# The input projection over two PSUM banks, its short half on two row groups, and the head transpose moved to another bank

### Which function is being tuned?

```python
ada = silu(c) @ W_ada + b_ada                    # c: (16, 1, 144)
shift_msa, scale_msa, gate_msa, shift_mlp, scale_mlp, gate_mlp = split(ada, 6)
h = layernorm(x) * (1 + scale_msa) + shift_msa   # x: (16, 128, 144)
q, k, v = split(h @ W_qkv + b_qkv, 3)            # W_qkv: (144, 432); 16 heads of 9
o = softmax(q * 9 ** -0.5 @ k.T) @ v             # by sequence and head
x = x + gate_msa * (o @ W_proj + b_proj)
x = x + gate_mlp * (gelu(modulated(layernorm(x)) @ W_fc1 + b_fc1) @ W_fc2 + b_fc2)
U, _ = qr(P)                                     # P: (144, 64)
R = expm(A(silu(c) @ W.T + b))                   # A: 64 x 64 skew matrices, one per sequence
x = x + (x @ U @ R - x @ U) @ U.T
```

### What does the change do?

Four things are changed. For sequences 4 to 15 the projection's 432 columns are written as two halves of 216, into banks 4 and 5; the long half (128 features) runs as two matmuls, and the short half (16 features and the bias) as two matmuls on two row groups of 32, with the second copy of its rows of weights at partitions 32 to 63. For that the columns of the weights lie as v, q, k, the input's short transpose is done by two matmuls that write partitions 0 to 31 and 32 to 63, and the replicated modulation (`mod2r`) is made in iteration 2 and for all four kinds. For the other sequences the short half is cut from 128 rows to 32. The normalized heads of all but the last two sequences are transposed into columns 256 to 511 of bank 6, where the output projection then writes, ahead of the generator's stage; ScalarE copies them ahead of the generator's evacuations.

```diff
+        def head_T(b):
+            bk, at = (6, 256) if b < B - 2 else (5, 0)
+            return bank[bk][:, at:at + 128], bank[bk][0:C2, at + 128:at + 256]
+        APART = 4
+        HALF = 3 * C // 2
+        ORDERS = ((slice(C, 3 * C), slice(0, 2 * C)), (slice(0, C), slice(2 * C, 3 * C)))
+        def in_two(b):
+            return within(b, APART, B - 1)
...
+            sp.wait_ge(k_pad, 1)
+            to, of = slice(HALF, 3 * C), slice(HALF - C, 2 * C)
+            sp.dma_start(wqkv2[32:32 + C2, to], W_qkv[C1:C, of]).then_inc(s_ldr, 16)
+            sp.dma_start(wqkv2[32 + C2:32 + K2, to], b_qkv[of].rearrange("(a n) -> a n", a=1)).then_inc(s_ldr, 16)
...
-            act.dma_start(wqkv1[:, :], W_qkv[0:C1, :]).then_inc(s_ldq, 16)
+            for to, of in ORDERS:
+                act.dma_start(wqkv1[:, to], W_qkv[0:C1, of]).then_inc(s_ldq, 16)
             act.wait_ge(k_pad, 1)
-            act.dma_start(wqkv2[0:C2, :], W_qkv[C1:C, :]).then_inc(s_ldq, 16)
-            act.dma_start(wqkv2[C2:K2, :], b_qkv.rearrange("(a n) -> a n", a=1)).then_inc(s_ldq, 16)
+            for to, of in ORDERS:
+                act.dma_start(wqkv2[0:C2, to], W_qkv[C1:C, of]).then_inc(s_ldq, 16)
+                act.dma_start(wqkv2[C2:K2, to], b_qkv[of].rearrange("(a n) -> a n", a=1)).then_inc(s_ldq, 16)
...
-                for t, m, n in ((hT1[:, :], mod1, C1), (hT2[0:C2, :], mod2, C2)):
-                    nc.scalar.activation(t, bank[4][0:n, (0 if n == C1 else 128):(128 if n == C1 else 256)], ACT.Identity,
-                                         bias=m[:, 0, b:b + 1], scale=m[:, 1, b:b + 1]).then_inc(s_hT, 1)
+                n, m = (64, mod2r) if in_two(b) else (C2, mod2)
+                nc.scalar.activation(hT1[:, :], bank[4][:, 0:128], ACT.Identity,
+                                     bias=mod1[:, 0, b:b + 1], scale=mod1[:, 1, b:b + 1]).then_inc(s_hT, 1)
+                nc.scalar.activation(hT2[0:n, :], bank[4][0:n, 128:256], ACT.Identity,
+                                     bias=m[0:n, 0, b:b + 1], scale=m[0:n, 1, b:b + 1]).then_inc(s_hT, 1)
...
+                if closing(b):
+                    normalized_copied(b - 2)
                 if power(b):
                     evacuated((N1, N2, N3)[b - POWER], 5, s_Np, b - POWER + 1, s_N)
                 if squaring(b):
                     evacuated(Xm, 5, s_Xp, b - SQUARE + 1, s_X)
                     evacuated(Ym, 4, s_Xp, b - SQUARE + 1, s_Y)
-                if closing(b):
-                    normalized_copied(b - 2)
...
-            def any_and_replicas(b):
+            def replicas(b):
+                pe.wait_ge(s_QT, b + 2)
+                pe.wait_ge(s_rep, 1)
+                pe.wait_ge(s_mod, 8)
+                mm(bank[4][:, 32:32 + 4 * B], rep[:, :, :].rearrange("p a n -> p (a n)"),
+                   mod2[:, :, :].rearrange("p k b -> p (k b)"), start=True, stop=True).then_inc(s_repP, 1)
+            def any_scaled(b):
...
+                if b == ENTRIES:
+                    replicas(b)
...
                 pe.transpose(bank[4][:, 0:128], xn[:, 0:C1], ident[:, :])
-                pe.transpose(bank[4][0:C2, 128:256], xn[:, C1:C], ident[:, :]).then_inc(s_xnT, 1)
+                if in_two(b):
+                    for r in range(2):
+                        ins = mm(bank[4][32 * r:32 * r + 32, 128:256], xn[:, C1:C1 + 32], ident[:, :], start=True, stop=True)
+                    ins.then_inc(s_xnT, 1)
+                else:
+                    pe.transpose(bank[4][0:C2, 128:256], xn[:, C1:C], ident[:, :]).then_inc(s_xnT, 1)
...
-                mm(bank[4][:, 0:3 * C], hT1[:, :], wqkv1[:, :], start=True, stop=False)
-                mm(bank[4][:, 0:3 * C], hT2[:, :], wqkv2[:, :], start=False, stop=True).then_inc(s_qkv, 1)
+                if not in_two(b):
+                    mm(bank[4][:, 0:3 * C], hT1[:, :], wqkv1[:, :], start=True, stop=False)
+                    mm(bank[4][:, 0:3 * C], hT2[0:32, :], wqkv2[0:32, :], start=False, stop=True).then_inc(s_qkv, 1)
+                    return
+                pe.wait_ge(s_QM, b - 1)
+                if b == APART:
+                    pe.wait_ge(s_ldr, 16 * 2)
+                own = (bank[4][:, 0:HALF], bank[5][:, C:C + HALF])
+                for r in range(2):
+                    mm(own[r], hT1[:, :], wqkv1[:, HALF * r:HALF * r + HALF], start=True, stop=False)
+                for r in range(2):
+                    rows = slice(32 * r, 32 * r + 32)
+                    ins = mm(own[r], hT2[rows, :], wqkv2[rows, HALF * r:HALF * r + HALF], start=False, stop=True)
+                ins.then_inc(s_qkv, 1)
...
-                pe.transpose(bank[5][:, 0:128], ON[:, 0:C1], ident[:, :])
-                pe.transpose(bank[5][0:C2, 128:256], ON[:, C1:C], ident[:, :]).then_inc(s_OnT, 1)
+                main, rest = head_T(b)
+                pe.transpose(main, ON[:, 0:C1], ident[:, :])
+                pe.transpose(rest, ON[:, C1:C], ident[:, :]).then_inc(s_OnT, 1)
...
+                if closing(b):
+                    normalized_T(b - 2)
                 if not 0 <= b < ENTRIES:
                     generator_stage(b)
                 step(b, 2)
                 if 0 <= b < ENTRIES:
                     generator_stage(b)
-                if closing(b):
-                    bank5_read(b)
-                    normalized_T(b - 2)
                 if weighing(b):
                     scores_T(b - 1, 1)
                 step(b, 3, projection if closing(b) else None)
                 if scoring(b):
-                    if closing(b):
-                        pe.wait_ge(s_oT, 2 * b - 2)
-                    else:
-                        bank5_read(b)
+                    bank5_read(b)
                     queries_again_T(b)
...
-            pe.wait_ge(s_ldq, 48)
+            pe.wait_ge(s_ldq, 96)
```

More of the change, by code:

```diff
@@ L84, in adaln_block_then_rotation @@
     WK = NSK // WP
-    N_ID, N_FILL, N_STACK = 8, 14, 4
+    N_ID, N_FILL, N_STACK = 8, 15, 4
     VS, VO = 48, 16
@@ L140, in adaln_block_then_rotation @@
         rstd = sb("rstd", [128, B])
-        xn = sb("xn", [128, C])
+        xn = sb("xn", [128, C1 + 32])
         hT1, hT2 = sb("hT1", [C1, 128]), sb("hT2", [128, 128])
@@ L158, in adaln_block_then_rotation @@
         hT2q = [sb(f"hT2q{p}", [128, 512]) for p in range(2)]
-        rep, onerow, mod2r = sb("rep", [C2, FK, 32]), sb("onerow", [128, 1]), sb("mod2r", [128, 2, B])
+        rep, onerow, mod2r = sb("rep", [C2, FK, 32]), sb("onerow", [128, 1]), sb("mod2r", [128, 4, B])
         gT = [sb(f"gT{p}", [128, FK, 512]) for p in range(2)]
@@ L192, in adaln_block_then_rotation @@
         flag = sb("flag", [1, 2], I32)
+        s_ldr = sem("s_ldr")
         s_ldc, s_lda, s_ldb, s_ldq, s_ldp, s_ldm, s_ldP = (
@@ L518, in modulated @@
                 wait(act, s_qkv, b)
-                for t, m, n in ((hT1[:, :], mod1, C1), (hT2[0:C2, :], mod2, C2)):
-                    nc.scalar.activation(t, bank[4][0:n, (0 if n == C1 else 128):(128 if n == C1 else 256)], ACT.Identity,
-                                         bias=m[:, 0, b:b + 1], scale=m[:, 1, b:b + 1]).then_inc(s_hT, 1)
+                if b == APART:
+                    act.wait_ge(s_mod2r, 2)
+                n, m = (64, mod2r) if in_two(b) else (C2, mod2)
[3 more added lines that the diff above has]
+                                     bias=m[0:n, 0, b:b + 1], scale=m[0:n, 1, b:b + 1]).then_inc(s_hT, 1)
             def modulated_main(b):
@@ L549, in stacked, with slots @@
                 wait(act, s_kT, b)
+                def slots(t, at):
+                    return t[:, :, at:at + D].rearrange("p (n h) d -> p n h d", n=2)
                 def per_head(which):
-                    return bank[4][:, C * which:C * which + C].rearrange("p (h d) -> p h d", h=H)
-                nc.scalar.activation(qstk[b % 2][:, :, 0:D], per_head(0), ACT.Copy, scale=SCALE).then_inc(s_stk, 1)
-                nc.scalar.activation(kstk[:, :, 0:D], per_head(1), ACT.Copy).then_inc(s_stk, 1)
+                    at = (C, 2 * C, 0)[which]
+                    if in_two(b) and which == 0:
+                        return banks[:, 4:6, C:HALF].rearrange("p n (h d) -> p n h d", d=D)
+                    if in_two(b) and which == 1:
+                        return bank[5][:, HALF:HALF + C].rearrange("p (n h d) -> p n h d", n=2, h=H // 2)
+                    return bank[4][:, at:at + C].rearrange("p (n h d) -> p n h d", n=2, h=H // 2)
+                nc.scalar.activation(slots(qstk[b % 2], 0), per_head(0), ACT.Copy, scale=SCALE).then_inc(s_stk, 1)
+                nc.scalar.activation(slots(kstk, 0), per_head(1), ACT.Copy).then_inc(s_stk, 1)
                 wait(act, s_pv, 2 * b - 4)
-                nc.scalar.activation(V[b % 3][:, :, VO:VO + D], per_head(2), ACT.Copy).then_inc(s_V, 1)
+                nc.scalar.activation(slots(V[b % 3], VO), per_head(2), ACT.Copy).then_inc(s_V, 1)
             def exponentials(b, g):
@@ L572, in normalized_copied @@
                 act.wait_ge(s_OnT, b + 1)
```

(38 more changed lines are left out.)

### What does the profiler show before the change?

How to read it: one execution, slowest core, us unless ns; L and a number is a source line. 1 busy time by engine, 2 the same in 40 slices (tenths; PEclk the granted TensorE clock), 3 DMA queues, 4 the chain that set the end, 5 groups by cost and what they waited for, 6 DMA issues and landing times.

```text
span 285.3 us, 8968 instructions
## 1 busy us (share of the span) xinstructions
PE 254.8 (89%) x3219; PEld 177.4 (62%) x3219; DVE 194.8 (68%) x772; ACT 129.2 (45%) x274; POOL 108.8 (38%) x300
## 2 busy tenths in 40 slices
PE   1798899998998988999988798989787999999994
PEld 1646454666667666676665667676675646685983
DVE  7327965997768877789866856667676776741652
ACT  2015254655564544655534445654545275233021
POOL 7611452654333433565424234433234128840000
PEclk9999999999999979999999979999999999999998
DMA  7936300000000000000000000000000000000014
GB/s 192 274 97 212 125 6 10 11 11 7 5 3 2 2 3 0 2 3 5 2 2 0 3 2 2 2 2 6 2 2 1 5 0 0 2 0 0 3 41 126
DMA packets 9604, 8.41 MB, mean 29 GB/s; under 512 B 1888, under 2 KB 9158, under 8 KB 9432
## 3 DMA queue, kind: packets, MB, share of 16 engines
q1 hardware_dynamic: 9204, 7.07, 8.7%
q10 hardware_dynamic: 356, 0.75, 1.0%
HBM read 6.37 MB, written 1.20 MB: 27 GB/s over the span
## 4 chain that ended last, share of the span: by engine, by line
PE 81%; DVE 8%; issue 6%; ACT 2%; ACTq 1%; POOL 0%; DVEq 0%; POOLq 0%
PE banks L1363 7%; PE banks L1394 7%; PE banks L1406 6%; PE banks L1610 6%; PE banks L1358 5%; PE banks L1221 5%; PE banks L1594 5%; PE banks L1467 5%; PE banks L1422 5%; PE banks L1359 4%; PE banks L1443 2%; PE banks L1432 2%; PE banks L1600 2%; PE banks L1444 1%; PE banks L1612 1%
## 5 line engine op out<-in xcount | busy, mean ns | idle before, releaser
L421 POOL TENSOR_TENSOR shift<-rec,mhalf 64x1 f32<-64x1 f32 x63 | 34.3, 545 | 109.2 <-DVE rec L925 108.2
L988 DVE TENSOR_REDUCE qstk<-banks 128x8 f32<-128x1024 f32 x32 | 39.1, 1221 | 8.2 <-PE banks L1394 8.1
L562 ACT ACTIVATE E<-banks 128x1024 f32<-128x1024 f32 x32 | 32.8, 1024 | 6.3 <-PE banks L1406 5.9
L918 DVE TENSOR_SCALAR turned<-banks 128x1 f32<-128x1 f32 x64 | 9.7, 152 | 28.7 <-PE banks L1467 28.7
L1406 PEld LDWEIGHTS banks<-QM,KT 32*128 32x128 f32 x512 | 17.3, 185 | 14.9 <-issue 14.9
L1394 PE MATMUL banks<-KT,QT 32*128 32x128 f32 x512 | 24.2, 304 | 1.3 <-DVE wskT L744 0.9
L1406 PE MATMUL banks<-QM,KT 32*128 32x128 f32 x512 | 23.3, 295 | 1.5 <-issue 1.5
L1467 PE MATMUL banks<-Z,pick 64*64 64x65 f32 x256 | 21.2, 241 | 2.9 <-DVE Z L930 2.5
L1394 PEld LDWEIGHTS banks<-KT,QT 32*128 32x128 f32 x512 | 18.1, 193 | 7.9 <-issue 7.9
L1467 PEld LDWEIGHTS banks<-Z,pick 64*64 64x64 f32 x256 | 12.9, 133 | 13.4 <-issue 8.3
L1422 PE MATMUL banks<-E,V 128*32 128x128 f32 x512 | 20.6, 279 | 0.5 <-DVE tmp L936 0.5
(11 more groups left out here) (250 smaller groups left out, 541.8 us busy)
## 6 DMA issues: line engine op xcount, KB each, us to landing
gates<-gates_dram SPq DMA_DIRECT2D x1, 2304.0 KB, 10.1
x_all<-in_x_dram SPq DMA_DIRECT2D x4, 288.0 KB, 6.9
out_dram<-x_all SPq DMA_DIRECT2D x8, 144.0 KB, 2.0
wskew<-in_L_cond_W_dram SPq DMA_DIRECT2D x4, 283.5 KB
A<-v SPq DMA_DIRECT2D x63, 4.0 KB
wada<-in_L_cond_W_ada_dram ACTq DMA_DIRECT2D x1, 432.0 KB
wfc1a<-in_L_cond_W_fc_dram SPq DMA_DIRECT2D x1, 288.0 KB
wfc2a<-in_L_cond_W_fc_dram SPq DMA_DIRECT2D x1, 288.0 KB
```

Of the source, the lines that this page charges most:

```text
L421: nc.gpsimd.tensor_tensor(shift[upper64, :], rec[lower, :], mhalf[lower, 0:1], ALU.pow).then_inc(s_root, 1)
L562: nc.scalar.activation(E[:, g, :, :, :].rearrange("p r j t -> p r (j t)"), scored(g), ACT.Exp).then_inc(s_E, 1)
L988: nc.vector.tensor_reduce(qstk[b % 2][:, 8 * g:8 * g + 8, D:D + 1].rearrange("p (j r) a -> p r (j a)", r=4), scored(g).rearrange("p r (j m ...
```

### How fast was the old version?

| | before |
|---|---|
| median of 3 runs | 286.59 us (285.13 to 288.04) |
| the profiled execution: its time, its span | 287.11 us, 285.3 us |
| TensorE matmul (PE) busy | 254.8 us, 89% of the span |
| TensorE weight load (PEld) busy | 177.4 us, 62% |
| VectorE (DVE) busy | 194.8 us, 68% |
| ScalarE (ACT) busy | 129.2 us, 45% |
| GpSimd (POOL) busy | 108.8 us, 38% |
| share of PE in the chain that ended last | 81% (DVE 8%, issue 6%, ACT 2%) |
| mean granted TensorE clock | 0.984 of full |

### Faster or slower?

Change in run time: +1.2%.

| | before | after |
|---|---|---|
| median | 287.29 us (285.13 to 288.04, 4 runs) | 290.28 us (289.55 to 290.44, 4 runs) |
| ratio to before | | 1.0117 (95%: 1.0068 to 1.0166) |
| span of the profiled execution | 285.3 us | 287.8 us |

What follows compares the result with a forecast made beforehand. TensorE was taken to bound the attention loop. Terms -4.3 - 4.5 + 1.2 + 1.0 + 0.3 gave -6.3 us; 5 us was kept for losses to the elimination chain and ScalarE: 281.5 us, range 278.0 to 285.5.

Steps and rivals of the forecast that it cites:

- The two halves should overlap, about 0.36 us saved in each of 12 iterations: Projection in the attention loop: short half's two 216-column halves overlap on two row groups, saving 4.3 us in 12 iterations.
- The input's short transpose costs about 0.1 us more: Attention loop: the 0.11 us transpose becomes two two-pass matmuls on separate column groups, adding 1.2 us in 12 iterations.
- 4.5 us of the waits before the transpose of the normalized heads will be gone: TensorE's 6.3 + 1.3 us wait for bank 5: 4.5 us gone, the rest met again before the second query transpose.
- Iteration 2 waits for a query copy, 1 us; the split loads cost 0.3 us: Additions: a query copy before iteration 2's replicas, about 1 us; split loads at the start, perhaps 0.3 us.
- VectorE waits for TensorE, so time taken off TensorE should mostly come back: Elimination steps in the loop: VectorE idles 28.7 us for TensorE's pivot rows, so TensorE savings should mostly shorten the time.
- Sixteen iterations of roughly 13 to 14 us: Attention loop: claimed iteration count and length, with TensorE ending last in each iteration.
- The strongest way to the other side, 290 us: the row groups do not overlap: Projection rival: no overlap, extra weight loads show, bank 5 wait fully paid; 290 us. Slower by over 1%: chance 0.07.

### Why was the prediction wrong?

The main cause of the slower time is TensorE's clock at the start of the program, and one matmul for which the prediction's sum has no term: the start cost 2.8 us, and the loop, where 5 us were to be saved, gave back almost nothing. For the sequences that are not split, the change also cut the short half from 128 rows (mostly zero weights) to 32. For the first sequence that matmul comes while TensorE is still at 1.2 GHz. In the traces with 128 rows, 2.4 GHz came at about 20 us in three executions and at 24.4 us in one; in the two traces with 32 rows it came at about 26.4 and 27.1 us. After the change the first input transpose in the loop starts 2.8 us later (40.87 against 38.05 us), and the span grew by 2.5 us. With that one matmul put back to 128 rows (and, for that, the second copy of the short half's weights in a tile of its own), the changed kernel took 285.92 us beside 287.54 us for the kernel before (ratio 0.9987, 0.9938 to 1.0037) and was no longer slower; with that one matmul cut to 32 rows, the kernel before took 288.88 us (ratio 1.0071, 1.0031 to 1.0112). The 32 rows' matmul itself is only 0.29 us longer, 1.73 us against 1.44 us. Why fewer rows put off the rise is not shown; the runs do not part the rows from these 0.29 us.

The times say more than the medians. At mean granted clocks of 0.991 to 0.994 the kernel before took 285.3 to 286.2 us in 12 executions and 287.5 to 288.6 us in 11, with nothing between; the changed kernel with the matmul put back took 284.7 to 284.9 us in 5 and 287.4 to 287.5 us in 4. The kernel before with the matmul on 32 rows took 287.9 to 288.9 us in all 6 at these clocks, and no execution of either kernel with 32 rows fell below 287.9 us. The gap of about 2.5 us is near what an early rise saves: of two traces with the same instructions up to there, the first input transpose in the loop starts at 37.85 us in the one that rose at 19.8 us and at 39.91 us in the one that rose at 24.4 us. So the 128 rows seem to allow an early rise, in about half of the executions, and the 32 rows none. As one execution of each kernel was traced, that the two groups are early and late rises is inferred, not shown.

The prediction's steps, one by one:

- "The two halves should overlap, about 0.36 us saved in each of 12 iterations": right. From the projection's start to the end of the score products behind it an iteration took 2.30 us and takes 1.93 us, 0.37 us less.
- "The input's short transpose costs about 0.1 us more": mis-sized. The one transpose instruction took 0.11 us; the four instructions of the two matmuls take 0.34 us, 0.23 us more, so 2.8 us in 12 iterations and not 1.2 us. The Trainium skill, "TensorEngine Tiling (Array Packing)", section "Restrictions", says that column tiling switches off the transpose mode for float32. No run here tries that mode on column groups: the kernel uses plain matmuls there, four instructions per sequence where there was one transpose.
- "4.5 us of the waits before the transpose of the normalized heads will be gone": this step failed. Of 7.6 us all but 0.6 us did vanish there, but TensorE's waits for elimination steps rose from 2.5 to 11.1 us. The old wait lay inside the time that the fourth elimination step needs behind the third: 1.91 us from rows to rows before, 1.73 us in the same iteration after the move, with 0.37 us of transposes taken out of the stretch. With the move alone, the kernel took 286.88 us, ratio 1.001 (0.9967 to 1.0054). The prediction read VectorE's 28.7 us of idle time in front of the pivot rows as slack; it is the other half of a round trip, in which VectorE waits for rows and TensorE then waits for VectorE.
- "Iteration 2 waits for a query copy, 1 us; the split loads cost 0.3 us": both too high. The stretch with the replicas, from one input transpose to the next, grew from 10.62 to 11.23 us, 0.6 us, and nothing was lost at the loads (the first projection starts at 16.03 against 16.04 us).
- "VectorE waits for TensorE, so time taken off TensorE should mostly come back": only in part. With the heads left in bank 5, the 0.14 us net that projection and input transposes took off TensorE came back as 0.13 us in an iteration with a fourth step (11.04 against 11.17 us), but not in the next, which has none (11.06 against 10.99 us). In that stretch the chain of waits that ended last, before the change on TensorE but for two waits of 0.63 us, lies from 123.0 to 133.5 us on VectorE and GpSimd, elimination steps for the most part: work that had been hidden behind TensorE now ends last. With the heads moved, the 0.37 us taken out between the third and the fourth step gave only 0.19 us there. In an iteration with a fourth step, -0.37 us (projection), +0.23 us (input transposes) and +0.18 us (heads moved: 0.37 us added elsewhere, 0.19 us gained between the steps) leave +0.04 us; from the fourth step of one iteration to that of the next the traces have 11.17 us before and 11.22 us after.
- "Sixteen iterations of roughly 13 to 14 us": too long. From one input transpose to the next the kernel before takes 9.8 to 14.1 us, 11.8 us in the mean.
- "The strongest way to the other side, 290 us: the row groups do not overlap": the time came near by luck, the mechanism did not. The groups overlap; the slow start is what was missing from the list.

How far the loop alone gained lies below the intervals: with the start mended the changed kernel is within 0.6% of the kernel before on either side, and with the heads put back as well its ratio is 0.997 (0.992 to 1.002). Executions with like clocks and within the same of the two groups give a hint. The changed kernel with its start mended is 0.6 to 0.8 us below the kernel before; with the move of the heads alone there is no gain (285.5 to 286.1 beside 285.3 to 286.2 us); with the heads back in bank 5, at a granted clock of 1.00, it is about 1 us (283.0 beside 283.9 and 284.1 us, 285.6 to 285.7 beside 286.75 us). These are few executions, sorted after the fact. Why the half-clock stretch in the loop lasted longer in the one profile of the changed kernel than in that of its mended form (granted clock 0.83 against 0.91 in 160 to 180 us) stays open.

### What carries over to other kernels?

Read the start of a program by the duration of equal instructions: where the same matmul takes 0.59 us and later 0.35 us, the clock rose in between, and a change to TensorE's work ahead of that point can move it. Here one matmul made smaller (32 rows, zeros left out) cost 2.8 us at the start and saved nothing. When times fall into two groups at the same granted clock, compare group with group and not only the medians. Before counting a wait as gone, ask what the next instruction in the list would wait for: a wait inside the round trip of a dependent chain only moves to the chain's next step, as 7.6 us of waits here came back as 8.7 us. And a short operation replaced by "the same on two groups" should be costed by its instructions, here one transpose against four matmul instructions.

### What was not expected of the hardware?

- With a float32 matmul of 432 columns over 32 rows of the array, in place of 128 rows with mostly zero weights, TensorE stayed at half speed until 26.4 and 27.1 us in two traces; with 128 rows it did so until about 20 us in three traces and 24.4 us in one. The granted clock column read 1.00 throughout; only durations (0.21 against 0.11 us per transpose) showed it.
- The rise varies between executions: with the same instructions up to there it came at 19.8 us in one trace and at 24.4 us in another.
- Inside the loop the clock fell to half after TensorE had stood idle for 1.86 us at one elimination step, then worked on for 1.5 us; the granted clock was 0.83 over the 20 us around it. The idle time alone does not decide it: with the heads moved alone, TensorE stood idle for 1.87 us at the same step, and the granted clock stayed at 1.00.
